# Expert layers: gate and up products in three fp32r passes instead of one fp32 product, the weight halves made per tile by three engines

## The chip, the cores and the metric

The kernel runs on one core of one Trainium2 chip. The core has five engines that run side by side and meet only at semaphores: PE (TensorE, matrix products), DVE (VectorE), ACT (ScalarE), POOL (GpSimd) and SP (SyncE, which here only issues transfers). The metric is the time on the device of one execution of the whole program, in microseconds (us). Before the change its median over 3 runs is 2492.03 us.

## The reference, cut to what matters

A model of two layers over 2048 tokens of 256 features. Each layer has a mixer (a Mamba scan in layer 0, two attentions in layer 1) and a mixture of 8 experts, of which each token takes 2. The change is in the experts alone. Per expert they compute:

```python
# layer 0: F = 688
g = jnp.einsum('th,efh->etf', xf, gate_w)
u = jnp.einsum('th,efh->etf', xf, up_w)
y = jnp.einsum('etf,ehf->eth', jax.nn.silu(g) * u, down_w)
# layer 1: F = 512
for e in range(E):
    h = jax.nn.silu(xt @ w1[e]) * (xt @ w3[e])
    out = out + w[:, e:e + 1] * (h @ w2[e])
```

## The kernel before

The program runs its stages one after another. The function `moe` is called twice, once per layer (layer 0 with F = 688, layer 1 with F = 512). It sorts the token choices by expert into `S` = 39 tiles of 128 rows, each of one expert, whose number is in `texp`. All weights of all experts are loaded into SBUF (`wg`, `wu`, `wd`). Then a loop over the 39 tiles runs on four engines at once:

- POOL gathers the rows of tile i+4 into a ring of four buffers `xin` (line 1013) and, when the result `yo` of tile i is ready, adds it to the output rows in HBM with an indirect transfer (the scatter, line 1027).
- PE transposes the rows (`turn_x`, line 1142), multiplies them with the gate and the up weights (`gate_up`, line 1154: 8 products of 344 columns in layer 0, 4 of 512 columns in layer 1), transposes the hidden values (`turn_h`, line 1165) and multiplies with the down weights (`down`, line 1173). The order on PE is gate_up(i), turn_x(i+1), down(i-1), turn_h(i).
- ACT applies silu to the gate product (line 1066) and copies the transposed hidden values out of PSUM (line 1072).
- DVE copies the transposed rows out of PSUM (`take_x`, lines 1315 to 1320), multiplies silu with the up product (`hidden`, line 1336) and scales the result (`take_y`: line 1325 ahead, line 1329 after `down`).

An fp32 product is two instructions on PE in the trace: the 16 instructions of gate_up in layer 0 are 8 products. In the attentions of the same program products are already made in three fp32r passes (lines 1677, 1691, 2360): high half times high half, high times low, low times high. There ACT makes the high half by a copy that rounds, and DVE or POOL makes the low half as the difference.

Each engine takes its instructions in the order in which the code writes them. A waiting instruction holds up all that stands behind it on its engine. The semaphores that matter: `xtp` (rows transposed), `xts` (rows taken), `gu` (gate and up done), `sg` (silu done), `h` (hidden done), `thp`, `hts`, `y` (down done), `ys` (result scaled), `ws` (the tile's weights of the tokens read), `add` (scatter landed).

## Time and profile before

| | us |
|---|---|
| median of 3 runs (2489.78 to 2494.69) | 2492.03 |
| the profiled execution, its own time | 2492.72 |
| its span in the trace | 2490.9 |
| PE busy (93% of the span) | 2315.0 |
| DVE busy (57%) | 1408.8 |
| POOL busy (45%) | 1122.2 |
| ACT busy (44%) | 1107.3 |
| lines 1154 gate and 1154 up, PE busy | 178.2 and 171.1 |

The span is divided among stages: the Mamba mixer, the experts of layer 0, the attentions, the experts of layer 1. A share of busy time over the whole span is a mean of all of them, so that a stage has to be read by itself, with windows and timelines. Busy times of PE overlap, since one product starts before the one before it has left the array: what an instruction costs there is the distance from its start to the start of the next. A granted clock of 1.00 in a row is 2.4 GHz and 0.50 is 1.2 GHz.

### The profile page before, as it was taken

How to read it: one execution, taken by the hardware profiler on the slowest of the kernel's cores; microseconds unless marked ns; L12 is line 12 of the kernel's file. 1: busy time of each engine (PE TensorE's matmuls, PEld its weight loads, DVE VectorE, ACT ScalarE, POOL GpSimd, SP SyncE). 2: the span in 40 equal slices, each digit the busy share in tenths (PEclk: the TensorE clock that was granted, in tenths of full speed). 3: DMA queues.
4: the chain of work that ended last, by engine and by line, in shares of the span. 5: the costliest groups of instructions: out<-in, count | busy, mean ns of one | idle time of the engine just before them, and what ended most of it. 6: DMA issues, size and time to landing. Idle time of an engine off the chain costs nothing. (4 is left out here: it accounts for less than half of the span.)

```text
span 2490.9 us, 33786 instructions
## 1 busy us (share of the span) xinstructions
PE 2315.0 (93%) x12278; PEld 1767.8 (71%) x12278; DVE 1408.8 (57%) x2745; ACT 1107.3 (44%) x1889; POOL 1122.2 (45%) x662
## 2 busy tenths in 40 slices
PE   6989999986999988999997989999999999949998
PEld 3368999973777767998895667777777777625554
DVE  4677888875222225545765866566466555453332
ACT  3476777722111115334434555645556465522221
POOL 0457999911323222443354455454545545203443
PEclk8899999997999999999999999999999999969999
DMA  3583371219412212000001000000000001064222
GB/s 115 214 345 115 91 297 69 105 54 308 104 31 32 33 24 77 1 1 1 1 1 53 24 1 20 24 1 20 1 24 1 20 9 34 1 199 132 44 43 33
DMA packets 109620, 168.28 MB, mean 68 GB/s; under 512 B 31250, under 2 KB 78482, under 8 KB 107412
## 3 DMA queue, kind: packets, MB, share of 16 engines
q1 hardware_dynamic: 94484, 145.35, 16.8%
q0 software_dynamic: 14976, 20.78, 5.1%
q8 instruction: 103, 1.69, 0.3%
q14 instruction: 57, 0.47, 0.1%
HBM read 118.57 MB, written 47.60 MB: 67 GB/s over the span
## 5 line engine op out<-in xcount | busy, mean ns | idle before, releaser
L672 POOL TENSOR_TENSOR mb_dbx<-mb_ud,mb_bb 128x1024 f32<-128x1024 f32 x128 | 301.9, 2362 | 77.7 <-DVE mb_h L522 38.7
L522 DVE TENSOR_TENSOR_SCAN mb_h<-ps,mb_dbx 128x1024 f32<-128x1024 f32 x128 | 292.1, 2288 | 60.1 <-ACT ps L635 49.6
L2403 PE MATMUL ps<-a_eT,a_v 128*128 128x512 f32 x576 | 296.9, 597 | 6.7 <-ACT a_eT L2284 6.6
L2240 POOL TENSOR_TENSOR a_e<-a_e,a_rc 128x1024 f32<-128x1024 f32 (+5 forms) x144 | 188.8, 1317 | 239.1 <-DVE a_rc L2153 238.3
L2284 ACT ACTIVATE a_eT<-ps 128x512 f32<-128x512 f32 x288 | 171.2, 594 | 228.2 <-PE ps L2393 226.9
L2163 DVE CUSTOM_DVE_ANT_0 ps<-ps,a_mask 128x1024 f32<-128x1024 f32 (+7 forms) x256 | 194.5, 760 | 137.8 <-PE ps L2382 136.1
L815 PE MATMUL ps<-mb_dg,mb_hts 128*128 128x128 f32 x2048 | 252.8, 277 | 5.2 <-DMA mb_dg<-mb_ddiag 4.8
L815 PEld LDWEIGHTS ps<-mb_dg,mb_hts 128*128 128x128 f32 x2048 | 241.5, 194 | 6.9 <-DMA mb_dg<-mb_ddiag 5.1
L1315 DVE COPY e_work<-ps 128x256 f32<-128x256 f32 x78 | 33.1, 425 | 357.0 <-PE ps L1142 357.0
L1907 POOL TENSOR_TENSOR a_elo<-a_e,a_ehi 128x1024 fp32r<-128x1024 f32 x48 | 117.6, 2449 | 205.9 <-PE ps L1691 105.6
L2268 ACT ACTIVATE a_e<-ps,a_nb 128x1024 f32<-128x1024 f32 (+5 forms) x192 | 156.1, 813 | 85.7 <-DVE a_nb L2165 80.0
L1173 PE MATMUL ps<-e_wd,e_work 128*128 (+1 forms) x780 | 189.0, 384 | 1.9 <-ACT e_work L1072 1.9
L1066 ACT ACTIVATE e_hid<-ps 128x688 f32<-128x688 f32 (+1 forms) x78 | 52.3, 670 | 300.4 <-PE ps L1154 300.4
L1154 PE MATMUL ps<-e_wg,e_work 128*128 x468 | 178.2, 518 | 4.7 <-issue 1.1
L644 ACT ACTIVATE mb_hts<-ps 128x512 f32<-128x512 f32 x256 | 139.3, 595 | 93.1 <-PE ps L800 93.1
L1154 PE MATMUL ps<-e_wu,e_work 128*128 x468 | 171.1, 502 | 0.0
L1027 POOL DMA_INDIRECT e_acc<-e_hid,e_ids x39 | 61.8, 1585 | 230.2 <-DVE e_hid L1329 230.2
L2382 PE MATMUL ps<-h_qkhi,h_wmhi 128*128 128x512 f32 (+3 forms) x288 | 148.5, 516 | 13.1 <-ACT a_e L2268 5.9
L1173 PEld LDWEIGHTS ps<-e_wd,e_work 128*128 128x128 f32 (+1 forms) x780 | 138.9, 190 | 30.0 <-issue 15.8
L1013 POOL DMA_INDIRECT e_xin<-e_rows,e_ids x78 | 77.0, 987 | 183.5 <-DVE e_ids L1304 160.1
L2393 PE MATMUL ps<-ident,a_e 128*128 128x128 f32 x992 | 150.5, 274 | 8.8 <-DVE hs L2211 6.1
L2222 POOL TENSOR_TENSOR x<-x 128x1024 f32<-128x1024 f32 x35 | 91.0, 2599 | 134.1 <-DVE x L2197 134.1
(399 smaller groups left out, 5332.2 us busy)
## 6 DMA issues: line engine op xcount, KB each, us to landing
mb_bb<-mb_db_rows SPq DMA_DIRECT2D x16, 1024.0 KB, 10.6
mb_dg<-mb_ddiag SPq DMA_DIRECT2D x15, 1024.0 KB, 12.5
e_wg<-in_g SPq DMA_DIRECT2D x8, 688.0 KB, 9.8
e_wu<-in_u SPq DMA_DIRECT2D x8, 688.0 KB, 10.3
e_wd<-in_d SPq DMA_DIRECT2D x8, 640.0 KB, 10.2
mb_ddiag<-mb_dbx SPq DMA_DIRECT2D x8, 512.0 KB, 3.5
mb_xz<-mb_dxa SPq DMA_DIRECT2D x8, 512.0 KB, 3.6
e_rows<-raw SPq DMA_DIRECT2D x2, 2048.0 KB, 8.7
```

What stands on the lines that cost most here:

```text
L522: dve.tensor_tensor_scan(h[:, at % 2, :], pair(at % 2), dbx[:, at % 2, :], 0.0, ALU.mult, ALU.add).then_inc(s_h, 1)
L672: pool.tensor_tensor(dbx[:, at % 2, :], ud[:, kk % 2, 0, :], bb[:, n, :], ALU.mult).then_inc(s_dbx, 1)
L815: mm = pe.matmul(ps[:, 6 + half, q * P:(q + 1) * P], hts[:, at % 2, c:c + P], dg[:, n, c:c + P], start=(n == 0 and q == 0), stop=(n == NS ...
L1154: mm = pe.matmul(ps[:, b0 + a, 0:FN], xT[:, i % 2, k * P:(k + 1) * P], w[:, ds(e), k, a * FN:(a + 1) * FN].rearrange("p a n -> p (a n)"), ...
L1173: mm = pe.matmul(ps[:, 6, 0:D], hT[0:n, i % 2, c * P:(c + 1) * P], wd[0:n, ds(e), c, :].rearrange("p a n -> p (a n)"), start=(c == 0), sto ...
L2163: own(dve.tensor_tensor_reduce(pair(n, (i + 1) * P), pair(n, (i + 1) * P), mask[:, L - (i + 1) * P:L], 1.0, -3e38, ALU.add, ALU.max, mx[:, ...
L2240: pool.tensor_tensor(probs(i, h), probs(i, h), rc[:, q:q + 1].to_broadcast([P, (i + 1) * P]), ALU.mult).then_inc(s["en"], 1)
L2268: act.activation(probs(i, h), pair(n, (i + 1) * P), ACT.Exp, bias=nb[:, q:q + 1], scale=SCALE, accum_out=sm[:, q:q + 1]).then_inc(s["e"], 1)
L2284: act.activation(eT[:, k % ER, :], ps[:, bank[what, u, i, h], :], ACT.Copy).then_inc(s["eT"], 1)
L2382: mm = pe.matmul(ps[:, o + t, 0:c1 - c0], qT[x_][j][:, i * P:(i + 1) * P], kT[y_][:, c0:c1], start=(x_ == y_), stop=(x_ == LO))
L2393: tr = pe.transpose(ps[:, bank[token], h * P:(h + 1) * P], probs(i, h, j * P, (j + 1) * P), ident[:, :])
L2403: mm = pe.matmul(ps[:, 6 + rows[u, i] % 2, :], v[:, j, u % 2, :], eT[:, k % ER, :], start=(j == 0), stop=(j == i))
```

## The change

Each gate and up product becomes three fp32r products. For these the weights have to be split into a high and a low half. The halves are kept in slots of a new area `under_x` that lies in the memory of `x` (5 slots of each half in layer 0, where a tile has 8 pieces of 344 columns, and 4 slots in layer 1, where a tile has 4 pieces of 512 columns). They are made anew for each tile and piece: ACT makes the high half (`high`), DVE the low half (`low`), except of a tile's last piece, whose low half is made by POOL (`low_last`). `take_x` now makes both halves of the rows. DVE makes `hidden` before `take_x` instead of after it, and silu waits for the gate half of the products only. ACT, DVE and POOL each read the expert's number into a register once per tile, as PE did. New semaphores are `high`, `low`, `lowp` (POOL's low halves) and `used` (a piece's three products issued and done, so that its slot is free).

```diff
-        work = sb("work", [P, max(2 * (KC + NF) * P, 2 * KC * 4 * P)])
+        work = sb("work", [P, 2 * NF * P])
+        hid = sb("hid", [P, 2 * F + 2 * D])
+        xTg = [area[:, 0:KC * 4 * P].rearrange("p (k n) -> p k n", k=KC) for area in (hid, work)]
         c = Carve(work[:, :])
-        xTg = c([2, KC, 4 * P])
-        c = Carve(work[:, :])
-        xT, hT = c([2, KC * P]), c([2, NF * P])
-        hid = sb("hid", [P, 2 * F + 2 * D])
+        hT = c([2, NF * P])
+        HI, LO = 0, 1
+        THREE = ((HI, HI), (HI, LO), (LO, HI))
+        PARTS = [(w, a, k) for w in range(2) for a in range(FB) for k in range(KC)]
+        NP = len(PARTS)
+        SLOTS = (NT * D - (2 * KC * P if hs is None else 0)) // (2 * FN)
+        part = [g.under_x[:, half * SLOTS * FN:(half + 1) * SLOTS * FN].rearrange("p (q n) -> p q n", q=SLOTS) for half in (HI, LO)]
+        if hs is None:
+            xT = [g.under_x[:, NT * D - 2 * KC * P:NT * D].rearrange("p (t n) -> p t n", t=2)]
+        else:
+            xT = [sb("xThi", [P, 2, KC * P], F32R)]
+        xT.append(sb("xTlo", [P, 2, KC * P], F32R))
...
+        def by_pool(n):
+            return n % NP == NP - 1
+        def piece(n, e):
+            w, a, k = PARTS[n % NP]
+            return (wg, wu)[w][:, ds(e), k, a * FN:(a + 1) * FN].rearrange("p a n -> p (a n)")
...
+            def low_last(i, e):
+                n = i * NP + NP - 1
+                pool.wait_ge(s_high, n + 1)
+                pool.tensor_tensor(part[LO][:, n % SLOTS, :], piece(n, e), part[HI][:, n % SLOTS, :].bitcast(F32), ALU.subtract).then_inc(s_lowp, 1)
             pool.wait_ge(s_acc, 16)
+            low_last(0, 0)
+            pool.wait_ge(s_texp, 1)
             for i in range(S):
                 if i + RING < S:
                     pool.wait_ge(s_xtp, i + 1)
                     pool.wait_ge(s_ws, i + 1)
                     gather(i + RING)
+                if i + 1 < S:
+                    low_last(i + 1, pool.value_load(texp[0:1, i + 1:i + 2], min_val=0, max_val=EXP - 1))
...
+            def high(n, e):
+                if n >= SLOTS:
+                    act.wait_ge(s_used, n - SLOTS + 1)
+                if n % NP == 0 and n // NP < EXP:
+                    act.wait_ge(s_w[n // NP], WPER)
+                act.activation(part[HI][:, n % SLOTS, :], piece(n, e), ACT.Copy).then_inc(s_high, 1)
+            act.wait_ge(s_id, 1)
+            act.wait_ge(s_acc, 16)
+            for n in range(SLOTS):
+                high(n, 0)
+            act.wait_ge(s_texp, 1)
+            e = 0
             for i in range(S):
-                act.wait_ge(s_gu, i + 1)
+                for n in range(i * NP + SLOTS, (i + 1) * NP):
+                    high(n, e)
+                act.wait_ge(s_used, i * NP + NP // 2)
                 if i > 0:
                     act.wait_ge(s_h, i)
                 act.activation(sg.rearrange("p (a n) -> p a n", a=FB), ps[:, 0:FB, 0:FN], ACT.Silu).then_inc(s_sg, 1)
+                if i + 1 < S:
+                    e = act.value_load(texp[0:1, i + 1:i + 2], min_val=0, max_val=EXP - 1)
+                    for n in range((i + 1) * NP, (i + 1) * NP + min(SLOTS, NP)):
+                        high(n, e)
                 act.wait_ge(s_thp, i + 1)
...
-            def gate_up(i, e):
+            def gate_up(i):
                 pe.wait_ge(s_xts, i + 1)
                 if i < EXP:
                     pe.wait_ge(s_w[i], WPER)
                 if i > 0:
                     pe.wait_ge(s_h, i)
-                for w, b0 in ((wg, 0), (wu, 2)):
-                    for k in range(KC):
-                        for a in range(FB):
-                            mm = pe.matmul(ps[:, b0 + a, 0:FN], xT[:, i % 2, k * P:(k + 1) * P],
-                                           w[:, ds(e), k, a * FN:(a + 1) * FN].rearrange("p a n -> p (a n)"),
-                                           start=(k == 0), stop=(k == KC - 1))
-                mm.then_inc(s_gu, 1)
+                for n, (w, a, k) in enumerate(PARTS, start=i * NP):
+                    if by_pool(n):
+                        pe.wait_ge(s_lowp, i + 1)
+                    else:
+                        pe.wait_ge(s_low, i * (NP - 1) + n % NP + 1)
+                    for x_, w_ in THREE:
+                        mm = pe.matmul(ps[:, 2 * w + a, 0:FN], xT[x_][:, i % 2, k * P:(k + 1) * P], part[w_][:, n % SLOTS, :],
+                                       start=(k == 0 and x_ == w_), stop=(k == KC - 1 and x_ == LO))
+                    mm.then_inc(s_used, 1)
...
             def take_x(i):
                 dve.wait_ge(s_xtp, i + 1)
                 if i >= 2:
-                    dve.wait_ge(s_gu, i - 1)
-                dve.tensor_copy(xT[:, i % 2, :], ps[:, 7, 0:D]).then_inc(s_xts, 1)
+                    dve.wait_ge(s_used, (i - 1) * NP)
+                own(dve.tensor_copy(xT[HI][:, i % 2, :], ps[:, 7, 0:D]))
+                dve.tensor_tensor(xT[LO][:, i % 2, :], ps[:, 7, 0:D], xT[HI][:, i % 2, :].bitcast(F32), ALU.subtract).then_inc(s_xts, 1)
                 dve.wait_ge(s_xin[i % RING], 16 * (i // RING + 1))
...
             def hidden(i):
                 dve.wait_ge(s_sg, i + 1)
+                dve.wait_ge(s_used, (i + 1) * NP)
                 if i > 0:
                     dve.wait_ge(s_thp, i)
                 dve.tensor_tensor(hh.rearrange("p (a n) -> p a n", a=FB), sg.rearrange("p (a n) -> p a n", a=FB),
                                   ps[:, 2:2 + FB, 0:FN], ALU.mult).then_inc(s_h, 1)
+            def low(n, e):
+                if by_pool(n):
+                    return
+                dve.wait_ge(s_high, n + 1)
+                dve.tensor_tensor(part[LO][:, n % SLOTS, :], piece(n, e), part[HI][:, n % SLOTS, :].bitcast(F32), ALU.subtract).then_inc(s_low, 1)
+            for n in range(SLOTS):
+                low(n, 0)
             take_x(0)
+            dve.wait_ge(s_texp, 1)
+            e = 0
             for i in range(S):
+                soon = range((i + 1) * NP, (i + 1) * NP + min(SLOTS, NP))
+                for n in range(i * NP + SLOTS, (i + 1) * NP):
+                    low(n, e)
+                if i + 1 < S:
+                    e = dve.value_load(texp[0:1, i + 1:i + 2], min_val=0, max_val=EXP - 1)
+                    for n in soon[:NP // 2 - 1]:
+                        low(n, e)
+                hidden(i)
                 if i + 1 < S:
                     take_x(i + 1)
-                hidden(i)
+                    for n in soon[NP // 2 - 1:]:
+                        low(n, e)
                 if i > 0:
                     take_y(i - 1)
```

On POOL, in the loop of layer 1, the rows of before alternate between one gather (of `e1_rows` into `e1_xin`) and one scatter (into `out_x`):

```order
L1013 DMA e1_xin<-e1_rows,e1_ids 128x264 [waits moe_ids,moe_rows]
L1013 DMA e1_xin<-e1_rows,e1_ids 128x264 x3
L1013 DMA e1_xin<-e1_rows,e1_ids 128x264 [waits moe_ws,moe_xtp,moe_acc]
L1027 DMA out_x<-e1_hid,e1_ids 2176x256 [waits moe_ys]
L1013 DMA e1_xin<-e1_rows,e1_ids 128x264 [waits moe_ws,moe_xtp]
```

The rows of the changed kernel at the same place are these, where `under_x` holds the weight halves and the six rows are one turn of the loop:

```order
L1056 DMA out_x<-e1_hid,e1_ids 2176x256 [waits e1_add,moe_ys]
L1033 DMA e1_xin<-e1_rows,e1_ids 128x264 [waits moe_ws,moe_xtp]
L1052 TENSOR_LOAD e1_texp
L1052 ISA x2
L1041 ISA [waits moe_high]
L1041 TENSOR_TENSOR under_x<-e1_wu,under_x 128x512
```

Between the gather and the next scatter now stand the reading of the expert's number and the low half of the last piece of the next tile but one, counted from the tile that the scatter above writes; it waits for ACT's high half, and it stands behind that scatter, which waits for `ys`.

On DVE, in the loop of layer 1, one turn of before, `take_x`, `hidden` and the two instructions of `take_y`:

```order
L1315 COPY e_work<-ps 128x256 [waits moe_gu,moe_xtp]
L1319 TENSOR_TENSOR e_wsel<-e_xin,e_ohe 128x8 [waits moe_ws,e1_xin3]
L1320 TENSOR_REDUCE e_wcol<-e_wsel 128x1 [waits moe_own]
L1336 TENSOR_TENSOR e_hid<-e_hid,ps 128x512 [waits moe_thp,moe_sg]
L1325 SCALAR_TENSOR_TENSOR e_hid<-e_gbd,e_isb,mod 128x256 [waits e1_add]
L1329 SCALAR_TENSOR_TENSOR e_hid<-ps,e_wcol,e_hid 128x256 [waits moe_ws,moe_y,moe_own]
```

And one turn of the changed kernel, from `hidden` of a tile to `take_y` of the tile before it:

```order
L1388 TENSOR_TENSOR e_hid<-e_hid,ps 128x512 [waits moe_thp,moe_used,moe_sg]
L1365 CAST e_xThi<-ps 128x256 [waits moe_used,moe_xtp]
L1366 TENSOR_TENSOR e_xTlo<-ps,e_xThi 128x256 [waits moe_own]
L1370 TENSOR_TENSOR e_wsel<-e_xin,e_ohe 128x8 [waits moe_ws,e1_xin2]
L1371 TENSOR_REDUCE e_wcol<-e_wsel 128x1 [waits moe_own]
L1395 ISA [waits moe_high]
L1395 TENSOR_TENSOR under_x<-e_wg,under_x 128x512
L1395 REGISTER_ALU [waits moe_high]
L1395 TENSOR_TENSOR under_x<-e_wu,under_x 128x512
L1376 SCALAR_TENSOR_TENSOR e_hid<-e_gbd,e_isb,mod 128x256 [waits e1_add]
L1380 SCALAR_TENSOR_TENSOR e_hid<-ps,e_wcol,e_hid 128x256 [waits moe_ws,moe_y,moe_own]
```

`hidden` has moved ahead of `take_x`. Behind `take_x`, which has one instruction more, stand two low halves of the next tile, and `take_y` has moved behind these.

## Rows read from the trace of the kernel before

**Rows 1.** Windows, one stretch of each expert layer: length, busy us (instructions), clock, DMA.
```profile
700.00:750.00 50.00, 50.00 (x215) 35.16 (x214) 13.96 (x36) 9.69 (x18) 15.22 (x12) 1.00 0.19 31
2300.00:2350.00 50.00, 49.34 (x179) 29.29 (x178) 17.15 (x48) 10.04 (x24) 21.29 (x17) 1.00 0.27 43
```

**Rows 2.** Timeline, layer 0, one tile: start, duration, engine, line, operation, [idle before].
```profile
704.93 2.48 PE L1154 MATMUL ps<-e_wg,e_work 128*128 x8
...
707.04 0.99 POOL L1013 DMA_INDIRECT e_xin<-e_rows,e_ids  x1 [0.30 <-issue]
...
709.56 0.38 PE L1142 MATMUL ps<-ident,e_xin 128*128 128x128 f32 x2
...
709.78 2.95 PE L1173 MATMUL ps<-e_wd,e_work 128*128 x12
...
710.59 0.87 DVE L1336 TENSOR_TENSOR e_hid<-e_hid,ps 128x688 f32<-128x688 f32 x1
...
712.66 0.88 PE L1165 MATMUL ps<-ident,e_hid 128*128 128x128 f32 x6
...
713.37 1.03 PE L1154 MATMUL ps<-e_wg,e_work 128*128 x3
```

**Rows 3.** Timeline, layer 1, one tile.
```profile
2324.02 1.98 PE L1154 MATMUL ps<-e_wg,e_work 128*128 x4
...
2327.55 0.38 PE L1142 MATMUL ps<-ident,e_xin 128*128 128x128 f32 x2
...
2327.75 0.60 ACT L1066 ACTIVATE e_hid<-ps 128x512 f32<-128x512 f32 x1 [3.12 <-PE ps L1154]
...
2328.31 0.16 DVE L1319 TENSOR_TENSOR e_wsel<-e_xin,e_ohe 128x8 f32<-128x8 f32 x1
...
2328.58 0.69 DVE L1336 TENSOR_TENSOR e_hid<-e_hid,ps 128x512 f32<-128x512 f32 x1
2329.19 0.48 DVE L1325 SCALAR_TENSOR_TENSOR e_hid<-e_gbd,e_isb,mod 128x256 f32<-128x256 f32 x1
...
2329.50 0.60 PE L1165 MATMUL ps<-ident,e_hid 128*128 128x128 f32 x4
2329.76 0.48 DVE L1329 SCALAR_TENSOR_TENSOR e_hid<-ps,e_wcol,e_hid 128x256 f32<-128x256 f32 x1
...
2330.18 1.12 PE L1154 MATMUL ps<-e_wg,e_work 128*128 x2
2330.52 1.59 POOL L1027 DMA_INDIRECT out_x<-e_hid,e_ids  x1 [3.28 <-DVE e_hid L1329]
```

**Rows 4.** Timeline of PE in the attention, fp32r matmuls of 512 and 256 columns.
```profile
1100.39 0.39 PE L1677 MATMUL ps<-h_hTlo,h_qkhi 128*128 128x512 f32 x1
...
1103.56 0.28 PE L1691 MATMUL ps<-a_vhi,a_ehi 128*128 128x256 f32 x1
...
1105.95 0.28 PE L1691 MATMUL ps<-a_vhi,a_elo 128*128 128x256 f32 x1
```

**Rows 5.** Groups of instructions by form: count | busy, mean ns | idle before.
```profile
L2256 ACT ACTIVATE h_whhi<-raw 128x512 fp32r<-128x512 f32 x17 | 10.6, 621 | 0.0
...
L2211 DVE TENSOR_TENSOR hs<-ps,hs 128x256 f32<-128x256 f32 x64 | 26.9, 421 | 46.3 <-PE ps L2412 45.7
...
L2232 POOL TENSOR_TENSOR h_whlo<-raw,h_whhi 128x512 fp32r<-128x512 f32 x17 | 27.0, 1591 | 0.0
...
L1918 POOL TENSOR_TENSOR h_whlo<-raw,h_whhi 128x512 fp32r<-128x512 f32 x3 | 3.9, 1309 | 0.0
```

**Rows 6.** Line 1180 (expert's index into a register): min/median/max ns, first and last start.
```profile
L1180 PEldq TENSOR_LOAD <-e_texp x78: 297/300/493, 592.2 to 2471.1; - x78
L1180 PEldq FUSED_REGOPS  x78: 151/151/165, 592.7 to 2471.4; - x78
```

**Rows 7.** Waits of PE, one row: in total us, times, longest us.
```profile
PE ps L2382 <- POOL h_wmlo L2227: 4.7, 1, 4.7
```

**Rows 8.** Windows of PE, the stretch behind this wait: length, busy, clock, DMA.
```profile
1331.00:1336.00 5.00, 4.16 (x14) 0.51 0.00 0
```

More of the change, by code:

```diff
@@ L865 @@
 MOE_SEMS = ("in", "acc", "rows", "pad", "own", "nrm", "xn", "wt", "cols", "modT", "res", "tr", "xT", "lg", "lgT",
-            "bt", "exd", "ex", "m", "rank", "oht", "v0", "ohs", "id", "ids", "texp", "xtp", "xts", "ws", "gu",
-            "sg", "h", "thp", "hts", "y", "ys",
+            "bt", "exd", "ex", "m", "rank", "oht", "v0", "ohs", "id", "ids", "texp", "xtp", "xts", "ws",
+            "sg", "h", "thp", "hts", "y", "ys", "high", "low", "lowp", "used",
             *(f"w{e}" for e in range(EXP)))
@@ L946, in moe @@
         *s_xin, s_add = g.pool_sems[layer]
-        s_xtp, s_xts, s_ws, s_gu, s_sg, s_h = sem("xtp"), sem("xts"), sem("ws"), sem("gu"), sem("sg"), sem("h")
+        s_xtp, s_xts, s_ws, s_sg, s_h = sem("xtp"), sem("xts"), sem("ws"), sem("sg"), sem("h")
         s_thp, s_hts, s_y, s_ys = sem("thp"), sem("hts"), sem("y"), sem("ys")
+        s_high, s_low, s_lowp, s_used = sem("high"), sem("low"), sem("lowp"), sem("used")
         block = ctx.enter_context(nc.Block())
@@ L1041, in _ @@
                         q = (r // (NG // B)) * 2 * KC + k
-                        ins = act.activation(xTg[:, r % 2, k, :], ps[:, 2 * (r % 2) + k, :], ACT.Identity,
+                        ins = act.activation(xTg[r % 2][:, k, :], ps[:, 2 * (r % 2) + k, :], ACT.Identity,
                                              bias=modT[:, q + KC:q + KC + 1], scale=modT[:, q:q + 1])
                     else:
-                        ins = act.activation(xTg[:, r % 2, k, :], ps[:, 2 * (r % 2) + k, :], ACT.Copy)
+                        ins = act.activation(xTg[r % 2][:, k, :], ps[:, 2 * (r % 2) + k, :], ACT.Copy)
                 ins.then_inc(s_xT, 1)
@@ L1101, in logits @@
                 for k in range(KC):
-                    mm = pe.matmul(ps[0:EXP, 4 + r % 2, :], rw[:, k, :], xTg[:, r % 2, k, :], start=(k == 0), stop=(k == KC - 1))
+                    mm = pe.matmul(ps[0:EXP, 4 + r % 2, :], rw[:, k, :], xTg[r % 2][:, k, :], start=(k == 0), stop=(k == KC - 1))
                 mm.then_inc(s_lg, 1)
@@ L1180, in _ @@
                 e = pe.value_load(texp[0:1, i:i + 1], min_val=0, max_val=EXP - 1)
-                gate_up(i, e)
+                gate_up(i)
                 if i + 1 < S:
@@ L2427, in program @@
     with ctx:
+        with nc.sbuf_tensor("under_x", [P, NT * D], F32R) as under_x:
+            g.under_x = under_x
         g.x = ctx.enter_context(nc.sbuf_tensor("x", [P, NT, D], F32))
```

## The prediction

> **What bounds the kernel now.** First the windows over a stretch of each expert layer: PE is busy for 50.00 and 49.34 of 50 us at a granted clock of 1.00, while DVE, ACT and POOL are each busy for 10 to 21 us [rows 1]. So the loop over the tiles is bound by PE, and only what happens in these two loops can change. Then a timeline of one tile in each layer, in which I read the distance between starts on PE. In layer 0 a tile takes 713.37 - 704.93 = 8.44 us: gate and up 4.63, turn_x 0.22, down 2.88, turn_h 0.71 [rows 2]. In layer 1 it takes 2330.18 - 2324.02 = 6.16 us, of which gate_up is 3.53, turn_x 0.22, down 2329.50 - 2327.77 = 1.73 and turn_h 0.68 [rows 3]. There are 39 tiles in each layer. What the reader is to see besides: POOL's two transfers of a tile stand directly behind one another (1.59 us, 0.30 us of nothing, 0.99 us), and the first of them starts only when DVE has finished the result: in layer 1 DVE ends at 2330.24 and POOL starts at 2330.52 [rows 2, 3]. Before the change that is covered, since nothing on PE waits for POOL but a gather four tiles ahead.
>
> **What PE saves.** The fp32r matmuls of the attention have starts 0.226 us apart at 512 columns (14 distances between 1100.39 and 1103.56) and 0.120 at 256 (20 distances to 1105.95) [rows 4]. For 344 columns that gives 0.156. Layer 0 now needs 24 x 0.156 = 3.75 us in place of 4.63, layer 1 12 x 0.226 = 2.72 in place of 3.53: 0.88 and 0.81 us per tile, 66 us over both layers if nothing else were late.
>
> **What ACT and DVE get.** ACT's high half costs 0.62 us at 512 columns [rows 5], four per tile in layer 1 and eight smaller ones (about 0.48) in layer 0. With silu and the copies that is about 4 and 5.5 us per tile, less than PE's tile. DVE's low half of 512 columns goes by `hidden`, also a difference or product of two tensors of this width: 2328.58 to 2329.19, 0.61 us [rows 3]; at 344 columns about 0.44, between that and the 0.42 at 256 [rows 5]. As sums, neither engine becomes the bound. Their order matters, though, because of what follows.
>
> **What is late next: POOL's turn.** The low half of a tile's last piece stands on POOL behind a gather and a scatter. Call the tile whose result is scattered i. Its `ys` needs down(i), which PE runs after gate_up(i+1). Behind this scatter stand the gather of i+5, the reading of the expert's number, and the last low half of tile i+2, without which gate_up(i+2) can't end. So there is a closed chain from the end of one gate_up to the end of the next. In layer 1, link by link, in us:
> last piece on PE, 3 x 0.226 = 0.68; PE to the next engine 0.20 (2327.55 to silu at 2327.75 [rows 3]); hidden 0.61; take_x 0.42 and 0.42 for its two halves of 256 columns [rows 5] and 0.27 for the two small instructions (2328.31 to 2328.58), 1.11; two low halves 1.22; line 1325 0.57 (2329.19 to 2329.76) and line 1329 0.48, 1.05; DVE to POOL 0.28 (2330.24 to 2330.52); scatter 1.59 and the gap 0.30; gather 0.99 [rows 2, 3]; the gap behind it 0.30; the low half on POOL 1.31 [rows 5]; to PE 0.10 (an estimate, half of the 0.20 above). Sum 9.74 us. PE isn't what delays `ys` in it: down ends 0.22 + 1.73 us after gate_up, while DVE comes to line 1329 only 0.20 + 0.61 + 1.11 + 1.22 + 0.57 = 3.7 us after it.
> The reading of the expert's number is not in this sum. On PE its load takes 0.30 us, and 0.5 us lie from the start of the load to the start of the register operation of 0.15 [rows 6], some 0.7 in all. On POOL it may lie under the gather or the gap (0) or wholly behind them (0.70). No row shows which; I take the middle, 0.35, and keep both ends. This gives 10.1 us.
> In layer 0 the same chain: last piece 0.47, 0.20, hidden 0.79 (0.87 [rows 2], less the 0.08 by which 0.69 and 0.61 differ in layer 1), take_x 1.11, two low halves 0.88, 1.05, 0.28, scatter and gap 1.89, gather 0.99 and gap 0.30, low half on POOL 0.92 (344/512 of 1.31 and a little), 0.10: 8.98, with 0.35 for the number 9.33 us. PE's own path through down (0.22 + 2.88 + 0.20 + 0.48) is 3.78 against 4.03 on DVE, so it is hidden.
>
> **PE's idle time and its clock.** If layer 1 turns in 10.1 us and PE has 2.72 + 0.22 + 1.73 + 0.68 = 5.35 us of work, PE waits some 4.7 us before every last piece. PE waited once for 4.7 us in the attention [rows 7], and in the 5 us around and behind the end of that wait the granted clock was 0.51, which is 1.2 GHz [rows 8]. At 1.2 GHz the last piece costs 0.68 more, and turn_x and down 2 x 1.95 + 0.20 + 0.48 = 4.58 against DVE's 4.19, 0.39 more: 1.07 us at most, 0 at least. Since the slow stretch of the row lies where the chain runs through PE, I take 0.6. Layer 1: 10.7 us. In layer 0 the wait is 9.33 - 7.56 = 1.8 us; I take no loss of clock there.
> The Trainium skill ("TensorE: Matmul & The Clock Gate", HAM oscillation) has the same mechanism as a loop that waits in every turn and is slow again after every wait. By that rule layer 1 would pay near the full 1.07; the one wait of rows 7 and 8 agrees, in that it was followed by the lower clock.
>
> **Start and end of the loops.** The first tile's halves are made while the first gathers run; only POOL's first low half comes behind four gathers, up to 1 us per layer. I put it at 0.
>
> **The sum.** Layer 0: 39 x (9.33 - 8.44) = 35 us. Layer 1: 39 x (10.7 - 6.16) = 177 us. Together 212 us slower, on the profiled execution's 2492.72: 2705 us. This execution is within 1 us of the median, so that no correction is needed. PE's saving of 66 us is wholly inside the waits.
>
> **Rivals.**
> 1. The chain without a loss of clock: layer 1 at 9.74 to 10.1, say 9.93, and layer 0 at 8.98. That is 39 x (0.54 + 3.77) = 168 us, about 2660. For it: the trace shows the long wait once, and it came after other work. Against it: it had the lower clock behind it. 0.22.
> 2. More than the forecast: the number wholly behind the gather, full loss of clock in layer 1 (10.44 + 1.07 = 11.5 us), POOL's low half at the 1.59 us that the same form took in the other place [rows 5] (11.8 us), and 10 us in layer 0, where POOL's half runs beside DVE's: 39 x (1.56 + 5.6) = 280, about 2775. 0.15.
> The Trainium skill ("SBUF — State Buffer", Who interferes with whom) says that a DVE instruction with two SBUF inputs and a GpSimd instruction that reads SBUF block each other for a whole instruction. In layer 0 three low halves of DVE fall beside POOL's; by that rule up to one of them, 0.44 us, would be added per tile, 17 us, and the 1.31 against 1.59 of rows 5 may be this rule at work, though nothing there shows the partner.
> 3. The other side: POOL is not on the path, and the kernel is faster by PE's 66 us, at 2427. The place is the last piece of gate_up, the price is 0, and it holds if POOL's low half is there before PE comes to it. That needs the chain to be under 5.35 us in layer 1 and 7.56 in layer 0. Even with all of DVE's and the number's parts set to nothing, the transfers, the down product and the half itself (0.68 + 0.22 + 1.73 + 0.20 + 0.48 + 0.28 + 1.89 + 1.29 + 1.31 + 0.10) make 8.2 us in layer 1, over the 6.16 of before. It would need transfers that leave POOL free at once. 0.04.
> For a time between these cases and that of before 0.01 is left.
>
> **How the numbers follow.** The forecast has 0.58. The range from 2645 to 2770 takes in rival 1 and most of the unknown costs of rival 2, and leaves out rival 3 and the upper tail. Within 0.2% (5 us, what a measurement of this kernel can tell from no change) 0.01, faster 0.04, slower 0.95.
>
> **What would show it.** In the changed profile: tiles 9.3 and 10 to 11 us long; PE's largest waits on the line of the gate and up product, released by POOL, once per tile, about 1.8 us in layer 0 and 4.5 in layer 1; POOL's scatter, gather and low half directly behind one another; fp32r products 0.156 and 0.226 us apart; a mean clock under 1.00 in the windows of layer 1. The prediction is wrong if PE's waits there are released by DVE or ACT, if the distance from POOL's gather to its low half isn't between 0.3 and 1.0 us, or if the second layer's tile is under 9.5 us.

## The result and the profile after

The changed kernel takes 2650.44 us (median of 4 runs, 2646.63 to 2654.60) against 2490.91 before (4 runs, 2488.60 to 2494.69). The ratio is 1.0639, with a 95% interval of 1.0614 to 1.0664. Forecast were 2705 us in a range of 2645 to 2770, so the result lies 55 us under the forecast and 5 us above the lower end of the range. The span of the profiled execution is 2644.8 us, 153.9 more than before.

The windows of the two expert layers, one stretch each. The columns are those of [rows 1]: length of the stretch, then busy us and number of instructions of PE, PE's weight loads, DVE, ACT and POOL, then the granted clock, the share of the DMA engines and GB/s.

```profile
700.00:750.00 50.00, 43.75 (x244) 36.98 (x245) 39.21 (x82) 24.19 (x57) 18.01 (x16) 1.00 0.18 31
2420.00:2470.00 50.00, 35.16 (x129) 27.03 (x128) 23.66 (x50) 17.53 (x35) 19.19 (x15) 0.81 0.16 25
```

PE, which was busy for 50.00 and 49.34 us of such a stretch [rows 1], is busy for 43.75 and 35.16 of 50 us, and in layer 1 its mean granted clock is 0.81. Neither ACT nor DVE is full. The largest wait of PE in the whole kernel, in total us, times and the longest, is new:

```profile
PE ps L1205 <- POOL under_x L1041: 159.4, 71, 4.3
```

Line 1205 is the fp32r product of gate and up, line 1041 the low half that POOL makes: 71 waits for 78 tiles. One turn of layer 1 in the timeline, which answers to [rows 3], from the end of a tile's gate and up to the next one's:

```profile
2420.61 0.63 PE L1190 MATMUL ps<-ident,e_xin 128*128 128x128 f32 x2
...
2420.91 0.69 DVE L1388 TENSOR_TENSOR e_hid<-e_hid,ps 128x512 f32<-128x512 f32 x1 [3.94 <-PE ps L1205]
...
2422.61 0.69 DVE L1395 TENSOR_TENSOR under_x<-e_wg,under_x 128x512 fp32r<-128x512 f32 x1
2423.22 0.68 DVE L1395 TENSOR_TENSOR under_x<-e_wu,under_x 128x512 fp32r<-128x512 f32 x1
2423.82 0.48 DVE L1376 SCALAR_TENSOR_TENSOR e_hid<-e_gbd,e_isb,mod 128x256 f32<-128x256 f32 x1
...
2424.75 0.48 DVE L1380 SCALAR_TENSOR_TENSOR e_hid<-ps,e_wcol,e_hid 128x256 f32<-128x256 f32 x1 [0.45 <-DVE e_hid L1376]
...
2425.51 1.59 POOL L1056 DMA_INDIRECT out_x<-e_hid,e_ids  x1 [6.40 <-DVE e_hid L1380]
...
2427.40 0.98 POOL L1033 DMA_INDIRECT e_xin<-e_rows,e_ids  x1 [0.30 <-issue]
...
2428.34 1.90 DVE L1395 TENSOR_TENSOR under_x<-e_wg,under_x 128x512 fp32r<-128x512 f32 x1 [3.11 <-ACT under_x L1096]
2428.40 1.28 POOL L1041 TENSOR_TENSOR under_x<-e_wu,under_x 128x512 fp32r<-128x512 f32 x1
...
2429.73 0.74 PE L1205 MATMUL ps<-under_x,e_xThi 128*128 128x512 f32 x2 [2.14 <-POOL under_x L1041]
...
2430.54 0.38 PE L1190 MATMUL ps<-ident,e_xin 128*128 128x128 f32 x2
```

The distance between the two starts of line 1190 (turn_x) is the tile, 9.93 us. In between the chain is to be read link by link: `hidden` at 2420.91, two low halves from 2422.61, line 1376 at 2423.82, line 1380 at 2424.75, the scatter at 2425.51, the gather at 2427.40, POOL's low half from 2428.40 to 2429.68, and PE's last piece at 2429.73, for which PE had waited 2.14 us here. The same in layer 0, which answers to [rows 2]:

```profile
755.15 0.38 PE L1190 MATMUL ps<-ident,e_xin 128*128 128x128 f32 x2
...
755.67 0.85 DVE L1388 TENSOR_TENSOR e_hid<-e_hid,ps 128x688 f32<-128x688 f32 x1
...
759.69 1.59 POOL L1056 DMA_INDIRECT e_acc<-e_hid,e_ids  x1 [5.18 <-DVE e_hid L1380]
...
761.58 0.99 POOL L1033 DMA_INDIRECT e_xin<-e_rows,e_ids  x1 [0.31 <-issue]
...
762.33 2.42 DVE L1395 TENSOR_TENSOR under_x<-e_wg,under_x 128x344 fp32r<-128x344 f32 x3 [0.86 <-ACT under_x L1096]
762.58 0.94 POOL L1041 TENSOR_TENSOR under_x<-e_wu,under_x 128x344 fp32r<-128x344 f32 x1
...
763.57 0.58 PE L1205 MATMUL ps<-under_x 128*128 128x344 f32 x2 [1.14 <-POOL under_x L1041]
...
764.15 0.38 PE L1190 MATMUL ps<-ident,e_xin 128*128 128x128 f32 x2
...
764.67 0.86 DVE L1388 TENSOR_TENSOR e_hid<-e_hid,ps 128x688 f32<-128x688 f32 x1
```

Here the tile is 764.15 - 755.15 = 9.00 us, and PE waits 1.14. DVE's three low halves beside POOL's take 2.42 us, and the next `hidden` starts at 764.67, about when they are done.

A layer has 39 tiles and so 38 distances between the starts of one `hidden` and the next. Their mean, and the mean of the 34 in the middle, without the first and the last three:

| us | before | after |
|---|---|---|
| layer 0, all 38 | 8.42 | 8.85 |
| layer 0, middle 34 | 8.44 | 9.02 |
| layer 1, all 38 | 6.16 | 9.94 |
| layer 1, middle 34 | 6.17 | 10.21 |

38 times the differences of the first and third line is 16 and 144 us. The first `hidden` of layer 0 starts 6.2 us earlier than before (595.5 against 601.7 us). That makes 154, the whole difference of the spans. Of the 6.2 us, 5.0 lie ahead of the expert layer: the last PE instruction of the Mamba mixer, whose code is the same, ends at 516.3 before and at 511.3 after, and in the executions profiled below it ends anywhere from 513.5 to 518.6. So these 5.0 us vary from one execution to the next and are no gain of the change. In the changed kernel the first distance of a layer is 6.6 and 6.1 us long, and the last three, whose tiles follow the last gather, are 7.5 to 8.4 us. What one turn costs is therefore read from the middle tiles.

### The profile page after: what moved, and what is told of

Read it like the earlier page. It is cut to its first block and busy times, and to the rows that moved or that the text cites. A ratio compares the mean times of both kernels' runs of the same rounds, so it can differ in the third digit from the quotient of the medians.

```text
span 2644.8 us, 36904 instructions
## 1 busy us (share of the span) xinstructions
PE 2314.6 (88%) x12746; PEld 1858.5 (70%) x12746; DVE 1694.7 (64%) x3213; ACT 1316.7 (50%) x2357; POOL 1212.9 (46%) x740
## 5 line engine op out<-in xcount | busy, mean ns | idle before, releaser
L1395 DVE TENSOR_TENSOR under_x<-e_wg,under_x 128x344 fp32r<-128x344 f32 (+1 forms) x234 | 177.5, 785 | 114.7 <-ACT under_x L1096 114.6
L1205 PE MATMUL ps<-under_x,e_xThi 128*128 128x512 f32 x312 | 119.1, 466 | 121.6 <-POOL under_x L1041 119.9
L1223 PE MATMUL ps<-e_wd,e_work 128*128 (+1 forms) x780 | 216.2, 425 | 1.9 <-ACT e_work L1120 1.9
L1978 POOL TENSOR_TENSOR a_elo<-a_e,a_ehi 128x1024 fp32r<-128x1024 f32 x48 | 116.5, 2427 | 209.9 <-ACT a_ehi L1832 105.3
L1096 ACT ACTIVATE under_x<-e_wu 128x344 fp32r (+3 forms) x234 | 116.6, 535 | 157.5 <-PE ps L1205 157.5
L1205 PE MATMUL ps<-under_x 128*128 128x344 f32 x624 | 156.6, 334 | 40.5 <-POOL under_x L1041 39.5
L1223 PEld LDWEIGHTS ps<-e_wd,e_work 128*128 128x128 f32 (+1 forms) x780 | 158.5, 216 | 36.0 <-issue 15.3
L1120 ACT ACTIVATE e_work<-ps 128x384 f32<-128x384 f32 (+1 forms) x156 | 59.8, 435 | 228.7 <-PE ps L1215 228.7
L1205 PE MATMUL ps<-under_x,e_xTlo 128*128 128x344 f32 (+1 forms) x468 | 168.2, 359 | 0.0
L1056 POOL DMA_INDIRECT out_x<-e_hid,e_ids x39 | 61.8, 1584 | 226.5 <-DVE e_hid L1380 223.6
L1205 PEld LDWEIGHTS ps<-under_x,e_xThi 128*128 128x128 f32 x312 | 59.5, 214 | 146.4 <-POOL under_x L1041 136.0
## 6 DMA issues: line engine op xcount, KB each, us to landing
e_wg<-in_g SPq DMA_DIRECT2D x8, 688.0 KB, 10.1
```

The costliest lines, as they stand in the source:

```text
L1096: act.activation(part[HI][:, n % SLOTS, :], piece(n, e), ACT.Copy).then_inc(s_high, 1)
L1205: mm = pe.matmul(ps[:, 2 * w + a, 0:FN], xT[x_][:, i % 2, k * P:(k + 1) * P], part[w_][:, n % SLOTS, :], start=(k == 0 and x_ == w_), stop ...
L1223: mm = pe.matmul(ps[:, 6, 0:D], hT[0:n, i % 2, c * P:(c + 1) * P], wd[0:n, ds(e), c, :].rearrange("p a n -> p (a n)"), start=(c == 0), sto ...
L1395: dve.tensor_tensor(part[LO][:, n % SLOTS, :], piece(n, e), part[HI][:, n % SLOTS, :].bitcast(F32), ALU.subtract).then_inc(s_low, 1)
```

## The experiments

All of them are edits of the changed kernel. "Less" and "more" are against its 2650.44 us, and the ratios against the kernel before the change, which ran beside each. Unless a text says otherwise, a tile's length is the mean of all 38 distances, as in the first and third line of the table.

**POOL scatters later (e1_late).** The scatter of tile i-1 stands where that of tile i stood, so that the low half of a tile doesn't come behind the scatter that waits for the tile before it.

```diff
+            def scatter(i):
+                pool.wait_ge(s_ys, i + 1)
... (the other wait and the transfer, as they stood in the loop)
                 if i + 1 < S:
                     low_last(i + 1, ...)
-                pool.wait_ge(s_ys, i + 1)
                 if i > 0:
-                    pool.wait_ge(s_add, 16 * i)
-                pool.indirect_dma_start(...)
+                    scatter(i - 1)
+            scatter(S - 1)
```

> POOL's order changed and nothing else: the scatter of a tile stands behind the last low half of the next tile but one instead of ahead of it. Theory (closed chain through POOL's scatter and gather): the low half is there before PE comes to it, the waits of PE on POOL (159 us) go, and the tile falls to PE's work with the three passes, about 7.6 to 7.8 us in layer 0 and 5.4 to 6.0 in layer 1, so 2435 to 2460 us in all, faster than before the change. Rival A (POOL is only the last to come; ACT's and DVE's added work or DVE's late take_y sets the tile): over 2600 us, with PE waiting on DVE instead. Rival B (port contention between DVE and POOL sets it): DVE's low halves beside POOL's still take up to 1.9 us and the time stays over 2550.

Measured: 2487.74 us, ratio 0.9988 (0.9978 to 0.9998), 163 us less, but 28 us over the 2435 to 2460 expected, and only 4 us under the kernel before the change. PE's waits for POOL on these lines fell from 159.4 us to 0.5. Layer 0 is at 7.74 us per tile, as expected, but layer 1 at 6.76, over the 5.4 to 6.0 expected. Its largest wait on these lines, and a stretch of its timeline in layer 1:

```profile
PE ps L1210 <- DVE under_x L1400: 38.2, 37, 1.6
```

```profile
2376.08 1.54 DVE L1375 TENSOR_TENSOR e_wsel<-e_xin,e_ohe 128x8 f32<-128x8 f32 x1
2376.29 1.30 POOL L1041 TENSOR_TENSOR under_x<-e_wu,under_x 128x512 fp32r<-128x512 f32 x1
...
2378.53 0.73 PE L1210 MATMUL ps<-under_x,e_xThi 128*128 128x512 f32 x2 [0.95 <-DVE under_x L1400]
```

Line 1375 is a product of 128x8 numbers that takes 0.16 us where POOL doesn't read (e10_late_memset, below). Here it takes 1.54 and ends 0.03 us after POOL's low half (2376.29 to 2377.59). It does so in 37 of its 78 instances, with 0.76 to 1.88 us, and takes 0.16 or 0.17 in the others. Behind it stand DVE's low halves, for which PE then waits. So the closed chain of the theory is shown by the fall of 163 us, and what came in its place in layer 1 is that POOL holds DVE up (e10_late_memset below takes this away).

**DVE makes all low halves (e2_dveall).** POOL's `low_last` and its number go, `low` no longer returns for the last piece, and PE waits for DVE's low half there too.

```diff
             def low(n, e):
-                if by_pool(n):
-                    return
                 dve.wait_ge(s_high, n + 1)
```

> POOL makes no low half, DVE makes the last piece's too. Theory: the chain through POOL is gone; DVE gets 0.44 and 0.61 us more per tile, which it has to spare: 2425 to 2450 us. Rival A (DVE is full): the tile is set by DVE, over 2550 us. Rival B (contention): DVE's mean for a low half falls from 785 ns to about 500 and 690 in the two layers, and by this alone part of the gain comes.

Measured: 2432.68 us, ratio 0.9772 (0.9755 to 0.9788). It beats the kernel before the change by 58 us, and only e10_late_memset, which leaves a part of the product out, comes as low. The windows:

```profile
700.00:750.00 50.00, 50.00 (x293) 44.55 (x292) 41.28 (x99) 31.72 (x77) 18.02 (x14) 1.00 0.23 36
2300.00:2350.00 50.00, 50.00 (x239) 39.22 (x238) 45.81 (x101) 31.73 (x65) 23.16 (x18) 1.00 0.29 49
```

PE is busy all the time at a clock of 1.00. The tiles are 7.55 and 5.49 us long, and with PE busy throughout that is PE's own work (7.56 and 5.35 by the forecast's terms). DVE has 41 and 46 of 50 us, so that it has little left to give.

**The low half twice (e3_double).**

```diff
+                pool.tensor_tensor(part[LO]...).then_inc(s_pad, 1)
+                pool.wait_ge(s_pad, i + 1)
                 pool.tensor_tensor(part[LO]...).then_inc(s_lowp, 1)
```

> POOL makes the last piece's low half twice, one after the other. Theory: every us added on POOL between its gather and its low half lengthens the tile by as much: 0.92 us + 0.1 in layer 0 and 1.28 + 0.1 in layer 1, 38 tiles each, 85 to 95 us more than the changed kernel, about 2740. Rival A (POOL is not in the chain): under 20 us more.

Measured: 2764.25 us, ratio 1.1096 (1.1073 to 1.1118), 114 us more, over the 85 to 95 expected. PE's wait for POOL grew with it:

```profile
PE ps L1207 <- POOL under_x L1043: 236.6, 76, 5.0
```

The tiles are 10.13 and 11.65 us long, 1.28 and 1.71 more. The added instruction and its wait, by the expectation's own terms, explain about 1.0 and 1.4 of these. The other 0.3 us in each layer was not measured by itself. Two things go with it in the trace: DVE's low halves of `e_wg` take 858 and 1100 ns in the mean, against 741 and 873 in the changed kernel (e7_memset below), and the mean granted clock of the execution is 0.933 against 0.949.

**PE kept busy in layer 1 (e4_warm).**

```diff
                     if by_pool(n):
+                        if hs is not None:
+                            for _ in range(4):
+                                pe.matmul(ps[:, 1, :], ident[:, :], mod[:, 0, 0:512], start=True, stop=True)
                         pe.wait_ge(s_lowp, i + 1)
```

> In layer 1 PE runs four fp32 products of 512 columns (about 3.4 us at 2.4 GHz) into an unused PSUM bank before it waits for the last piece; their results are not used. If the lower clock costs what was forecast (0.6 us of each tile in layer 1), the tile falls from 10.2 to about 9.6 to 9.9 us at a clock of 1.00, 10 to 25 us less than the changed kernel: 2625 to 2640. If the clock costs nothing, since the low clock falls into time in which PE waits, the time stays at 2650; if the added products were late themselves it would rise over 2660.

Measured: 2632.84 us, ratio 1.0569 (1.0552 to 1.0587), 17.6 us less although PE does 3.4 us more per tile. The window of layer 1 has the clock at 1.00, where the changed kernel has 0.81:

```profile
2420.00:2470.00 50.00, 46.98 (x178) 30.23 (x178) 23.45 (x52) 20.08 (x39) 21.06 (x17) 1.00 0.17 28
```

In the middle tiles the distance went from 10.21 to 9.48 us: the lower clock costs 0.73 us per tile in layer 1. In the mean of all 38 only 0.55 of it shows (9.94 to 9.39), since the added products make the first and the last three tiles longer, in which PE had waited less (the first 8.9 us instead of 6.1, the last three 8.6 instead of 8.2 to 8.4). In the changed kernel the lower clock lies where the chain runs through PE, in the turn shown above:

```profile
2420.50:2424.50 4.00, 4.00 (x12) 0.50 0.00 0
...
2429.70:2434.50 4.80, 4.77 (x24) 1.00 0.00 2
```

These are 0.50 (1.2 GHz) in the 4 us of the last piece and `down`, and 1.00 in the same part of the next turn. Some turns are slow and others aren't. From a turn_x to the turn_h behind it, which at full clock is 1.95 us, it is 1.95 us in 12 of 37 turns of layer 1, 3.6 to 3.8 in 11 and 2.6 to 2.8 in 14; in e4_warm it is 1.95 in all 37. The middle tiles of the changed kernel are 9.9 to 10.6 us long.

**take_y ahead of the low halves (e5_ty).**

```diff
                 if i + 1 < S:
                     take_x(i + 1)
-                    for n in soon[NP // 2 - 1:]:
-                        low(n, e)
                 if i > 0:
                     take_y(i - 1)
+                if i + 1 < S:
+                    for n in soon[NP // 2 - 1:]:
+                        low(n, e)
```

> DVE's order changed and nothing else: take_y of the tile before stands ahead of the next tile's low halves instead of behind them. Theory (the chain runs through DVE from the last piece to the result): in layer 1 DVE reaches line 1329's counterpart 1.22 us earlier, and down is done by then, so the tile gets up to 1.2 us shorter; in layer 0 only until down ends, 0.25 us: about 50 us less than the changed kernel, 2595 to 2610. Rival (POOL's own work, scatter, gather and low half, is full by itself): no change, since POOL has 3.9 of 10 us of work, this would be a surprise. Rival B: the low halves that are moved back are late for PE and take part of it back, 2610 to 2640.

Measured: 2614.50 us, ratio 1.0499 (1.0482 to 1.0517), 36 us less, short of the 50 expected (2595 to 2610). The number lies in the range of the expectation's rival B, low halves of DVE that come late for PE, but such waits make up only 4.2 us in this trace. Layer 0 has 8.62 us per tile (0.24 less, as expected), layer 1 has 9.21 (0.73 less instead of 1.2). One turn of layer 1:

```profile
2403.42 0.63 PE L1190 MATMUL ps<-ident,e_xin 128*128 128x128 f32 x2
...
2405.39 0.47 DVE L1376 SCALAR_TENSOR_TENSOR e_hid<-e_gbd,e_isb,mod 128x256 f32<-128x256 f32 x1
...
2406.93 0.60 PE L1215 MATMUL ps<-ident,e_hid 128*128 128x128 f32 x4
2407.19 0.48 DVE L1380 SCALAR_TENSOR_TENSOR e_hid<-ps,e_wcol,e_hid 128x256 f32<-128x256 f32 x1 [1.33 <-issue]
```

and the window of PE in it (length, busy, clock, DMA):

```profile
2403.40:2407.00 3.60, 3.60 (x12) 0.56 0.00 0
```

DVE had line 1376 done at 2405.86. But line 1380 waited until 2407.19, since `down` ended only at 2406.93, where turn_h starts, 3.51 us after turn_x's start at 2403.42 instead of 1.95: PE ran it at a granted clock of 0.56. So once DVE's link is shorter, the chain goes over PE. That is where I put the 0.5 us by which the tile fell short of 1.22; it isn't shown by a run of its own.

**Zeros instead of the low half (e7_memset).**

```diff
-                pool.tensor_tensor(part[LO]..., piece(n, e), part[HI]..., ALU.subtract).then_inc(s_lowp, 1)
+                pool.memset(part[LO][:, n % SLOTS, :].bitcast(F32), 0.0).then_inc(s_lowp, 1)
```

> The last piece's low half is left out: POOL writes zeros to its slot instead (a write without a read, some 0.35 and 0.5 us instead of 0.94 and 1.28 by the memset of 896 columns that takes 0.85). The output lacks that part of the product. Theory of the chain: 0.6 and 0.8 us less per tile, about 55 us less than the changed kernel, 2595. Contention theory: beside that DVE's first low halves of the next tile, which stand in the shadow of POOL's read (mean 741 and 873 ns for the gate pieces), go back to 514 and 692 ns, and layer 0 gains another 0.3 us per tile, 2583. Rival: if DVE's durations stay, it wasn't POOL's read that lengthened them.

Measured: 2584.21 us, ratio 1.0380 (1.0363 to 1.0397), 66 us less. The low halves of DVE that stand in the time of POOL's work, by form (count | busy, mean ns), in the changed kernel:

```profile
L1395 DVE TENSOR_TENSOR under_x<-e_wg,under_x 128x344 fp32r<-128x344 f32 x156 | 109.5, 741 | 34.7 <-ACT under_x L1096 34.7
L1395 DVE TENSOR_TENSOR under_x<-e_wg,under_x 128x512 fp32r<-128x512 f32 x78 | 68.0, 873 | 79.9 <-ACT under_x L1096 79.9
```

and with the zeros:

```profile
L1395 DVE TENSOR_TENSOR under_x<-e_wg,under_x 128x344 fp32r<-128x344 f32 x156 | 73.6, 513 | 34.7 <-ACT under_x L1096 34.7
...
L1395 DVE TENSOR_TENSOR under_x<-e_wg,under_x 128x512 fp32r<-128x512 f32 x78 | 54.0, 693 | 81.0 <-ACT under_x L1096 81.0
```

They are back at 513 and 693 ns, and not because they had moved away from POOL's instruction: 38 of the 156 and 14 of the 78 still run beside it, and these take 0.52 and 0.69 us, where the 35 and 12 beside POOL's difference took 1.57 and 1.94 in the median. POOL still writes the same slot; what the zeros leave out is its read. The `e_wu` halves, which lie elsewhere in the tile, are 512 and 684 ns in both kernels.

What it was worth is read from the distances in layer 0. Most of them fell from 9.00 to 8.22 us, 0.78 less. POOL's instruction gives 0.94 - 0.42 = 0.52 of it:

```profile
L1041 POOL MEMSET under_x<- 128x344 f32 x39 | 16.5, 423 | 8.8 <-ACT under_x L1096 8.8
```

The other 0.26 is the end of the contention, close to the 0.3 expected: from PE's last piece to `hidden`, which had to wait for DVE's three held low halves, it is 1.10 us in the turn of layer 0 shown above (763.57 to 764.67) and 0.84 here. The mean of all 38 fell by 0.61 only, because two tiles of this execution are 9.7 and 9.9 us long. In layer 1 the mean fell by 1.21 us (9.94 to 8.73), where POOL's instruction gives 0.73; the clock was higher as well (0.91 in 2400 to 2450 us, against 0.81), and the two weren't taken apart.

**The gather behind the low half (e8_gather_last).**

```diff
-                if i + RING < S: ... gather(i + RING)
                 if i + 1 < S:
                     low_last(i + 1, ...)
+                if i + RING < S: ... gather(i + RING)
```

> POOL's order changed: the gather stands behind the low half of the next tile's last piece instead of ahead of it, the scatter stays ahead of the low half. Theory: the chain loses the gather and the gap ahead of it, 0.99 + 0.30 us, in each tile of both layers as long as PE's own work is shorter: layer 0 from 9.0 to about 7.8, layer 1 from 9.9 to 8.6, some 95 us less than the changed kernel, 2550 to 2565. Rival (the gathered rows or the landing of the scatter are what ends last): no change, or a wait for the rows.

Measured: 2550.74 us, ratio 1.0239 (1.0222 to 1.0256), 100 us less. That is in the expected range of 2550 to 2565. Layer 0 is at 7.88 us per tile, 0.97 less, and layer 1 at 8.26, 1.68 less where the gather and its gap give 1.29; the clock is 0.91 in 2400 to 2450 us, against 0.81 in the changed kernel, which can be part of the rest. POOL and PE in layer 1:

```profile
2404.31 1.59 POOL L1056 DMA_INDIRECT out_x<-e_hid,e_ids  x1 [4.38 <-DVE e_hid L1380]
...
2405.36 1.84 POOL L1041 TENSOR_TENSOR under_x<-e_wu,under_x 128x512 fp32r<-128x512 f32 x1
...
2407.26 0.73 PE L1205 MATMUL ps<-under_x,e_xThi 128*128 128x512 f32 x2 [1.61 <-POOL under_x L1041]
2407.37 1.27 POOL L1033 DMA_INDIRECT e_xin<-e_rows,e_ids  x1 [0.16 <-issue]
```

POOL's low half is recorded from 2405.36, while the scatter runs until 2405.90; from there to its end at 2407.20 it takes 1.30 us, as elsewhere. PE still waits for it, 1.61 us here, but no gather stands in between. Together with e1_late it shows both of POOL's transfers as links of the chain.

**No number on POOL (e9_no_number).**

```diff
-                    low_last(i + 1, pool.value_load(texp[0:1, i + 1:i + 2], min_val=0, max_val=EXP - 1))
+                    low_last(i + 1, 0)
```

> POOL reads no expert number; it takes expert 0's weights for the low half of the last piece, so that this part of the product is wrong for the other experts. The forecast had 0.35 us per tile for the number in the chain: 27 us less than the changed kernel, 2623. The trace after shows the load at 760.0 to 760.5 while POOL still scatters, which makes it free: 2650, no change within 5 us.

Measured: 2648.64 us, ratio 1.0638 (1.0620 to 1.0655). That is no change: the number costs nothing. The trace of the changed kernel shows why (instructions of line 1052 in a stretch of layer 0, with min/median/max ns, first and last start):

```profile
L1052 POOLq TENSOR_LOAD <-e_texp x2: 283/286/288, 751.0 to 760.0; - x2
...
L1052 POOLq SEQ_ASSERT  x2: 18/18/18, 751.5 to 760.5; - x2
```

The load of the turn shown above starts at 760.0 and its last step at 760.5. POOL is still at the scatter then (759.69 to 761.28), and the gather only follows at 761.58. Neither the number nor a gap stands between the end of the gather (762.57) and the low half (762.58).

**Late scatter and zeros (e10_late_memset).** The edits of e1_late and e7_memset together.

> The order of e1_late (scatter behind the low half) and the zeros of e7_memset (POOL writes without reading; that part of the product is left out). In e1_late layer 1 stayed at 6.76 us per tile, against 5.49 in e2_dveall, with DVE's small product of 8 columns lasting 1.54 us beside POOL's low half. If POOL's read blocks DVE's instructions with two SBUF inputs, here this product is back at 0.16 us, PE's waits on DVE (38 us) go, layer 1 is at 5.5 to 5.6 and the time at 2433 to 2442 us. Rival (POOL's place in the order holds something else up, as the gathers): layer 1 stays near 6.7 and the time over 2475.

Measured: 2433.89 us, ratio 0.9775 (0.9759 to 0.9791), at the low end of the 2433 to 2442 expected. The small product of DVE, count | busy, mean ns:

```profile
L1375 DVE TENSOR_TENSOR e_wsel<-e_xin,e_ohe 128x8 f32<-128x8 f32 x78 | 12.2, 156 | 0.0
```

and the same product in e1_late:

```profile
L1375 DVE TENSOR_TENSOR e_wsel<-e_xin,e_ohe 128x8 f32<-128x8 f32 x78 | 59.9, 768 | 0.0
```

The window of layer 1:

```profile
2300.00:2350.00 50.00, 49.57 (x238) 38.97 (x237) 40.35 (x94) 31.38 (x65) 28.75 (x29) 1.00 0.32 51
```

It is back at 156 ns, and the tile of layer 1 is 5.50 us, where e1_late had 6.76. By itself the 156 ns would say little, since only one of these products now falls beside POOL's instruction; but 31 of DVE's differences of 512 columns do, and each takes 0.69 us, as alone. So the 1.26 us per tile that e1_late lost in layer 1 is POOL's read of SBUF beside DVE's instructions with two inputs in SBUF. In the time of the kernel the two edits differ by 2487.74 - 2433.89 = 54 us. The zeros also shorten POOL's own instruction, but PE waits for POOL only 0.5 us in all in e1_late, so that this has next to nothing to give.

## Why the prediction was right, point by point

**What PE saves.** Forecast 66 us if nothing else were late. e2_dveall, in which nothing else is late, is 58 us faster than before. Its tiles are 0.86 and 0.67 us shorter than before (8.42 and 6.16), forecast 0.88 and 0.81. The step is right in layer 0 and 0.14 us per tile too large in layer 1.

**ACT and DVE don't become the bound.** Right: with still more work on DVE, e2_dveall has PE busy throughout.

**The chain over POOL.** Right in its place and in its links, though not in all their sizes. The wait is on POOL in 71 of 78 tiles, once per turn as forecast, with a median of 1.14 us in layer 0 and 3.64 in layer 1 (forecast about 1.8 and 4.5). Taking the chain apart at the scatter (e1_late), at the gather (e8_gather_last), at DVE's order (e5_ty) or at the low half itself (e2_dveall, e7_memset) gives back 163, 100, 36, 218 and 66 us. Making one link longer (e3_double) costs more than its length.

One of the prediction's own signs of being wrong came true all the same: from POOL's gather to its low half it wanted 0.3 to 1.0 us, and it is 0.01 to 0.02. The sign was set on the size of that one link, and what it disproves is the size. The other two (waits of PE released by DVE or ACT, and a tile of layer 1 under 9.5 us) did not come.

**The sizes of the links.** The terms that were mis-sized, by the middle tiles:
- The number, forecast at 0.35 us as the middle of 0 to 0.70, is 0 (e9_no_number). It was the lower end.
- The gap behind the gather, taken as 0.30 from the one between scatter and gather, is 0.01 between the gather and the low half in the turn shown and 0.02 in the median of either layer. So the chain at full clock is 10.1 - 0.65 = 9.45 us in layer 1, and e4_warm, at full clock, has 9.48.
- The clock, forecast at 0.6 us per tile in layer 1, is 0.73 (e4_warm). With it, the terms give 10.18; the middle tiles have 10.21.
- Layer 0, forecast at 9.33, is 8.68 without the two terms, and its middle tiles are 9.0 long. The 0.32 us lie nearly whole in one link, from PE's last piece to `hidden`: 1.10 us instead of 0.47 + 0.20. By e7_memset 0.26 of them are the contention, which the sum had left out and the prediction had named beside rival 2.
- The short first and last tiles of each layer were not in the sum. They take off about 6 us in layer 0 and 10 in layer 1, and the sum counted 39 turns where there are 38 distances, 5 us more.

The two wrong terms of 0.65 us in 78 tiles are 51 us. That they come so near to the whole miss of 55 is in part luck: the ends and the count take off another 21 us, and the contention and the clock, which were put too low, give 18 back.

**The clock.** [rows 7] and [rows 8] were one wait of 4.7 us with 1.2 GHz behind it. The waits of 2.1 to 4.3 us in the changed kernel have it too, but not each: 25 of 37 turns, and 0.81 in the mean of the stretch above. Paid in full in every turn it would have been 1.07 us per tile, and e4_warm measured 0.73. The Trainium skill ("TensorE: Matmul & The Clock Gate", HAM oscillation) tells of a loop that starts slow after its wait in every single turn; these traces agree with it in most turns and not in all, and the middle value of 0.6 was nearer than the full one. It had been a choice between two ends and not a reading.

**Contention.** In the traces a DVE instruction with two SBUF inputs that meets POOL's difference stands still until that one has ended, 1.54 instead of 0.16 us in e1_late and 1.90 instead of 0.69 in the changed kernel, of which 0.56 lie behind POOL's end. Six of DVE's differences with one input in PSUM (`e_xTlo`) run beside POOL's in e1_late and take 0.42 to 0.43 us, as elsewhere. POOL's zeros hold nobody up (e7_memset, e10_late_memset). The rule of the Trainium skill ("SBUF — State Buffer", Who interferes with whom), by which a DVE instruction with two SBUF inputs contends with a GpSimd instruction that reads SBUF and not with one that only writes it, agrees with this.

One thing the records leave open: DVE's held product starts 0.21 us ahead of POOL's recorded start, longer than its own 0.16. In layer 1 of the changed kernel the contention lay in DVE's idle time (12 of 39 tiles, where `hidden` started later anyhow), in layer 0 it cost 0.26 us of most tiles. The prediction named it for layer 0 only, at up to one low half of DVE, 0.44 us per tile, and as an upper bound that holds. It didn't see that DVE is held until POOL's instruction ends, whatever its own length, which is what e1_late then paid in layer 1.

**The rivals.** Rival 1 (no loss of clock, 2660) has the nearest number, 10 us off where the forecast is 55 off, but for another reason than its own, since there was a loss of clock and it was the number and the gap that were free. That the result still lies in the range, 5 us above its lower end, is owed to the room that the range left for this rival. Rival 2 fell with the number. Rival 3, at 2427, is what the kernel comes to once POOL's low half is no link of the chain (e2_dveall, 2432.68).

## What to carry to other kernels

An engine that is busy for 18 or 19 of 50 us, as POOL is in the two windows above, can still be late in every turn. What counts is what stands ahead of the new instruction on its queue, and what that waits for: here the scatter of a tile, which waits for PE's `down` of that tile, while PE's gate and up product two tiles on waits for the low half that stands behind the scatter. Before work is put on an idle engine, follow its queue once around the loop; if the way leads back to the waiting engine, the sum of the links is the new length of the turn, where it is longer than the busiest engine's own work. Moving the wait behind the work, or the work to an engine that has no such wait, took 163 and 218 us off. The first left POOL's read beside DVE's, and that is nearly all of the difference between the two.

## What the hardware showed that was not expected

- DVE's product of 128x8 numbers, 0.16 us alone, took 1.54 us beside a POOL difference of 1.30 us and ended 0.03 us after it. The price follows the length of POOL's instruction, not its own.
- POOL's sequencer ran ahead of POOL's transfers: a register load and two further steps (0.5 us in all) were done at 760.5, while the scatter ahead of them ran until 761.28, and the gather that is written ahead of them started only at 761.58. The gap of 0.30 us seen between two transfers on POOL doesn't stand between a transfer and an arithmetic instruction (0.01 us).
- Giving PE useless products, about 3.4 us of them per tile of layer 1, made the changed kernel 17.6 us faster; the clock stayed at 1.00 (2.4 GHz) in the window where it had been 0.81. It was still 142 us slower than the kernel before the change.
